# Late side halves moved into the next attention's loop, and one pair's rounding split between two engines

## The chip, the cores and the metric

The kernel runs on one core of a Trainium2 chip, in one launch. The time is device microseconds of one execution; the profile's span, from its first to its last instruction, is some two microseconds shorter. The core's engines are TensorE (PE, with its weight loads as PEld), VectorE (DVE), ScalarE (ACT), GpSimd (POOL) and SyncE (SP), which issues the DMAs.

## What is computed

Two transformer layers over 448 tokens (8 x 56, width 256): each has self attention, cross attention and a mixture of experts, with a layer norm after each. Layer 1's cross attention (here "cross attention 2") works on keys and values that are projected from the context of 12,000 rows and depend on nothing in layer 0, so that they can be computed at any earlier time. Layer 0's cross attention ("cross attention 1") quantises its operands and its probabilities. Cut to what matters:

```python
def _L0_xattn_ref(x, cond, Wq, bq, Wkv, bkv, Wp, bp):
    ...
    attn = jnp.einsum('bhqd,bhkd->bhqk', q, k)
    attn = jax.nn.softmax(attn.astype(jnp.float32), axis=-1)
    attn = _fq_unsigned(attn, axis=-1)
    out = jnp.einsum('bhqk,bhkd->bhqd', attn, v)
    ...
def _L1_xattn_ref(hidden_states, audio_tokens, attention_mask, Wq, bq, Wk, bk, Wv, bv, Wo, bo, ...):
    q = _nan_clean(proj(hs, Wq, bq, S))
    k = _nan_clean(proj(at, Wk, bk, T))
    v = _nan_clean(proj(at, Wv, bv, T))
    ...
x = _layernorm(x + _L0_attn_ref(x, ...))
x = _layernorm(x + _L0_xattn_ref(x, ctx_2048, ...))
x = _layernorm(x + _L0_ffn_ref(x, ...))
x = _layernorm(x + _L1_attn_ref(x, ...))
x = _layernorm(x + _L1_xattn_ref(x, ctx_2048, mask, ...))
x = _layernorm(x + _L1_ffn_ref(x, ...))
```

## The kernel before, in words

Six stages follow each other: self attention 1, cross attention 1, an MLP with experts, self attention 2, cross attention 2, experts. Every stage is a block in which each engine has its own instruction stream, written by hand; semaphores join them, and all engines meet at the end of a block.

**Side halves.** While cross attention 1 runs, TensorE also projects the context for cross attention 2. The context is cut into 48 units of 250 rows. A unit has four parts, the halves: two of keys (kind 0), two of values (kind 1). A half is two products in float32 over the two halves of the width (`side`, L989 to L1016; the matmuls are L1009 and L1013). Another engine adds the bias on the way from PSUM to SBUF, and SP stores the result in device memory. The first 168 halves (`EARLY_PARTS`, 42 units) go into cross attention 1's first pass, seven per step. The last 24 (`SIDE_LATE`, 6 units) go into its last pass, one per step, in the ring of PSUM banks; VectorE takes both kinds there (`take_side`, L1251 to L1277). SP loads the rows of a unit three units ahead (`load_unit`, L669) and stores the keys at L775, the values at L781.

**The loop of cross attention 1.** `TIMES` is 218 steps; `steps(T)` (L484) gives the order of the work in one step to all engines alike. In steps 0 to 191 VectorE takes maxima of scores (L1212). In steps 26 to 217 the scores are made again, four tiles of 125 keys per step for a pair of heads, and for each tile: TensorE scores it (L1028), ScalarE takes the exponential of 125 x 896 numbers (L1425), GpSimd rounds it to integers in float16 (L856), and TensorE adds the sums (`total_product`, L1040) and the products with the values (`value_product`, L1051), two tiles at a time and one step late. The tiles sit in six slots: the exponential of tile n waits until tile n - 6 is rounded and summed, the rounding until its product is done. Scores have two pairs of PSUM banks. Of the 768 tiles of eight pairs of heads, the last pair's 96 (672 to 767) are made in steps 194 to 217; steps 192 to 217 have no maxima any more and are called the last pass here.

```python
                    if n >= SLOTS:
                        act.wait_ge(s["rounded"], n - SLOTS + 1)
                        act.wait_ge(s["totals"], (n - SLOTS) // 2 + 1)
```

**Self attention 2** (L1590) makes queries, keys and values, then runs 16 groups (four heads of one pair of samples) through a software pipeline of 19 rounds. In round g, TensorE scores group g, transposes the probabilities of group g - 2, multiplies those of group g - 3 with the values, and then runs two filler products (`keep_busy`, L107) that write a bank nobody reads (`attention_tensor`, L159). 22 more fillers stand ahead of the loop. VectorE adds the mask and takes the row maximum of group g, then normalises the probabilities of group g - 1 (`attention_vector`, L193). ScalarE takes the exponentials, and copies the transposed probabilities and the output.

**SP in self attention 2** issues 8 loads for cross attention 2 (four halves of a sample, keys at L2054 and values at L2055) and then the 9 loads of the last stage's expert weights (`load_expert`, L2065), and waits for nothing. The loads are needed one and two stages later.

```python
                for n in range(4):
                    load_half(sp, k, n)
                for i in range(EXPERT_LOADS):
                    load_expert(sp, k, d, k.experts_loaded, i)
```

## Time and profile before

| | us |
|---|---|
| time, median of 3 runs | 1870.62 |
| lowest and highest of them | 1866.06 and 1872.87 |
| the profiled execution's own time | 1867.82 |
| its span in the profile | 1866.1 |
| mean granted clock of TensorE | 0.985 |

Times in the profile are microseconds from the span's start; an instruction's mean is in nanoseconds. PE is TensorE, PEld its weight loads, DVE VectorE, ACT ScalarE, POOL GpSimd, SPq SyncE's queue of DMA issues. "L856" is line 856 of the kernel. In a name such as `c_values<-c_ps` the left is written and the right is read; the shapes behind it are partitions x elements. A float32 matmul is several instructions. In the order of time, a row merges consecutive instructions of a kind (x8 means eight of them); the number in brackets is how long the engine had been idle before it and what ended that.

### The profile page before, as it was taken

The page shows a single profiled execution, that of the slowest core. Times are in us where ns is not written, and L with a number is a line of the kernel's source. Part 1 is how long each engine was busy: PE and PEld are TensorE (multiplying, and loading weights), DVE is VectorE, ACT ScalarE, POOL GpSimd, SP SyncE. Part 2 cuts the span into 40 slices and gives each one's busy share as a digit, 9 for nine tenths or more (in the row PEclk, how much of TensorE's full clock was granted, in tenths as well). Part 3 has the DMA queues.
Part 4 walks back from the last instruction along what each step waited for, and adds up shares of the span by engine and source line. Part 5 has one row for each costly group of instructions (what it writes and reads, how often), then busy time and mean ns, then how long its engine had stood idle before and what let it go on. Part 6 is the DMA issues. An engine that isn't in the chain of part 4 may idle for free. (4 is left out here: it accounts for less than half of the span.)

```text
span 1866.1 us, 42246 instructions
## 1 busy us (share of the span) xinstructions
PE 1747.8 (94%) x16477; PEld 900.9 (48%) x16477; DVE 1320.2 (71%) x2305; ACT 1131.5 (61%) x1689; POOL 969.3 (52%) x1021
## 2 busy tenths in 40 slices
PE   7989999989999999999999999999999888888898
PEld 3476788866666222222222222222333466666554
DVE  1362877787667999999999999999600364677622
ACT  2180566646633878878778887878877355565311
POOL 1010455539940888888788888888888110000000
PEclk9999999989999999999999999999999999899999
DMA  6002544457775011101110111100010262343000
GB/s 233 0 2 35 128 121 123 115 139 199 199 195 178 17 31 26 27 16 24 26 26 16 25 26 27 23 17 2 18 40 30 66 182 73 107 172 140 2 0 10
DMA packets 93732, 132.42 MB, mean 71 GB/s; under 512 B 9415, under 2 KB 83243, under 8 KB 93180
## 3 DMA queue, kind: packets, MB, share of 16 engines
q1 hardware_dynamic: 92684, 128.39, 25.4%
q8 instruction: 124, 2.03, 0.5%
q10 hardware_dynamic: 864, 1.51, 0.3%
q14 instruction: 60, 0.49, 0.1%
HBM read 89.78 MB, written 38.55 MB: 69 GB/s over the span
## 5 line engine op out<-in xcount | busy, mean ns | idle before, releaser
L1212 DVE TENSOR_REDUCE c_top<-c_ps 128x1 f32<-128x500 f32 x1344 | 815.5, 672 | 44.2 <-PE c_ps L938 37.9
L856 POOL TENSOR_SCALAR c_values<-c_values 125x896 f16<-125x896 f32 x768 | 721.5, 939 | 193.7 <-ACT c_values L1425 148.3
L1425 ACT ACTIVATE c_values<-c_ps 125x896 f32<-125x896 f32 x768 | 665.8, 917 | 173.4 <-PE c_ps L1028 158.9
L1040 PE MATMUL c_ps<-c_values,c_total 125*32 125x448 f32 x3072 | 369.9, 552 | 1.9 <-ACT c_values L1416 1.9
L938 PE MATMUL c_ps<-kx,c_qx 64*128 64x500 f16 x1152 | 285.2, 379 | 13.9 <-DVE c_top L1212 10.1
L1028 PE MATMUL c_ps<-c_qx,kx 64*125 64x448 f16 x1536 | 252.2, 366 | 0.0
L877 PE MATMUL c_ps<-shared_w,c_rows 128*125 128x256 f32 x768 | 183.1, 381 | 0.0
L1028 PEld LDWEIGHTS c_ps<-c_qx,kx 64*125 64x125 f16 x1536 | 105.3, 136 | 122.8 <-ACT c_values L1425 83.4
L877 PEld LDWEIGHTS c_ps<-shared_w,c_rows 128*125 128x125 f32 x768 | 144.9, 189 | 24.1 <-issue 0.2
L954 PE MATMUL c_ps<-kx,x_T 64*128 64x500 f16 x384 | 145.5, 379 | 3.3 <-DVE c_top L1212 3.2
L938 PEld LDWEIGHTS c_ps<-kx,c_qx 64*128 64x128 f16 x1152 | 71.8, 96 | 152.1 <-DVE c_top L1212 136.7
L1971 DVE TENSOR_SCALAR c_clipped<-c_ps,c_attend 125x896 f32<-125x896 f32 x96 | 105.9, 1144 | 43.8 <-PE c_ps L1815 43.8
L2113 POOL MEMSET f_select<- 8x1408 f32 x1 | 1.3, 1262 | 260.7 <-POOLq L1789 260.7
L1919 ACT ACTIVATE c_probs<-c_clipped 125x896 f32<-125x896 f32 x96 | 91.0, 949 | 65.1 <-DVE c_clipped L1971 52.8
L1040 PEld LDWEIGHTS c_ps<-c_values,c_total 125*32 125x32 f32 x3072 | 61.6, 108 | 112.8 <-issue 60.8
L954 PEld LDWEIGHTS c_ps<-kx,x_T 64*128 64x128 f16 x384 | 35.7, 93 | 162.4 <-DVE c_top L1212 147.8
L1051 PE MATMUL c_ps<-c_values 125*16 125x448 f16 x1536 | 107.0, 354 | 1.7 <-POOL c_values L856 1.7
L1009 PE MATMUL c_ps<-c_rows,shared_w 128*128 128x250 f32 x384 | 97.8, 390 | 8.4 <-DMA c_rows<-in_ctx_T 8.3
L1013 PE MATMUL c_ps<-shared_w,c_rows 128*125 128x256 f32 x384 | 97.3, 388 | 0.0
L1391 ACT ACTIVATE c_kback<-c_ps,c_sidebk 128x250 f32<-128x250 f32 x84 | 39.2, 466 | 95.1 <-PE c_ps L1009 95.1
L1273 DVE TENSOR_TENSOR c_halves<-c_ps,shared_rows 125x256 f32<-125x256 f32 x96 | 39.5, 421 | 80.1 <-PE c_ps L1013 77.4
L802 POOL TENSOR_TENSOR c_kback<-c_kback,c_kscale 125x512 f32<-125x512 f32 x48 | 51.6, 1075 | 84.5 <-ACT c_kback L1335 84.5
(282 smaller groups left out, 2167.2 us busy)
## 6 DMA issues: line engine op xcount, KB each, us to landing
c_rows<-in_ctx_T SPq DMA_DIRECT2D x96, 250.0 KB, 4.4
kx<-k_parts SPq DMA_DIRECT2D x192, 93.8 KB, 3.7
v<-c_halves SPq DMA_DIRECT2D x96, 132.8 KB
c_v<-v SPq DMA_DIRECT2D x16, 796.9 KB
k_parts<-c_parts SPq DMA_DIRECT2D x48, 250.0 KB, 2.6
k_T<-c_kback SPq DMA_DIRECT2D x48, 250.0 KB, 7.0
c_kT<-k_T SPq DMA_DIRECT2D x16, 750.0 KB
f_wgu<-in_f_Wgu SPq DMA_DIRECT2D x2, 1408.0 KB, 16.8
```

The source lines that it names most:

```text
L856: nc.gpsimd.tensor_scalar(probs[:, n % SLOTS], expo[:, n % SLOTS], ROUND_AT, 1.0, ALU.add, ALU.mult).then_inc(s["rounded"], 1)
L877: last = nc.tensor.matmul(bank[:, j * D:(j + 1) * D], rows[:, u % 3, c, j * KP:(j + 1) * KP], kv_w[:, c, of], start=False, stop=(c == C2 - 1),
L938: nc.tensor.matmul(ring(n)[:, 0:BLOCK], qx[of, pair, q0:q0 + 128], kx[of, pair % 2, at * BLOCK:(at + 1) * BLOCK], start=True, stop=True).t ...
L954: return nc.tensor.matmul(ring(place["mixed", T, 0])[:, 0:BLOCK], q_mixed[of, pair, :], kx[of, pair % 2, at * BLOCK:(at + 1) * BLOCK], sta ...
L1009: last = nc.tensor.matmul(bank[:, 0:UNIT], side_w[:, 0, c, half * 128:(half + 1) * 128], rows[:, a, c, :], start=(c == 0), stop=(c == C2 - 1))
L1013: last = nc.tensor.matmul(bank[0:KP, 0:D], rows[:, a, c, half * KP:(half + 1) * KP], side_w[:, 1, c, :], start=(c == 0), stop=(c == C2 - 1))
L1028: last = nc.tensor.matmul(ps[0:KP, 4 + 2 * (n % 2) + a, 0:TOKENS], kx[of, pair % 2, keys], qx[of, pair, :], start=True, stop=True)
L1040: last = nc.tensor.matmul(ps[32 * g:32 * g + 32, 3, 0:TOKENS], total[:], expo[:, n % SLOTS, g % 2, :], start=(at == 0), stop=False, skip_g ...
L1051: last = nc.tensor.matmul(ps[32 * g:32 * g + HD, 3, 0:TOKENS], v_steps[:, n % KT, h * HD:(h + 1) * HD], probs[:, n % SLOTS, g % 2, :], sta ...
L1212: nc.vector.tensor_reduce(top[:, pair % 2, tile, at:at + 1], ring(n)[:, 0:BLOCK], AX.X, ALU.max)\
L1425: nc.scalar.activation(expo[:, n % SLOTS], ps[0:KP, 4 + 2 * (n % 2):6 + 2 * (n % 2), 0:TOKENS], ACT.Exp, scale=UNSCALE, bias=LN255).then_i ...
L1971: nc.vector.tensor_scalar(clipped[:, n % CLIPPED].rearrange("p (a n) -> p a n", a=2), ps[0:KP, 2 * (n % BUFFERS):2 * (n % BUFFERS) + 2, 0: ...
```

## The change

The 24 late halves leave the last pass of cross attention 1 and go into self attention 2. There two halves stand ahead of the loop, in place of the 22 fillers, and 22 in the loop, 24 in 19 rounds, in place of the two fillers of a round; `attention_tensor` and `attention_vector` call them at the end of a round. The halves alternate between PSUM banks 6 and 7: TensorE makes a half when the one before the last has been taken. VectorE takes a round's halves one round later, after its own work. There are two buffers of rows, one of keys (both halves of a unit), and two of values. SP loads the first two units of rows ahead of the loads it had; its stores, the later loads of rows and its waits for them stand behind the expert loads. TensorE's output projection (banks 6 and 7) waits for the last half to be taken.

In the last pair of cross attention 1 (`SHARED_FROM` = 672), GpSimd rounds the even tiles only and VectorE the odd ones, with the same operation.

```diff
-def attention_tensor(nc, pe, k, s, score_operands, value_product, sc, pt, o, spare=None):
+def attention_tensor(nc, pe, k, s, score_operands, value_product, sc, pt, o, between=None):
...
-        if spare is not None:
-            keep_busy(nc, k, spare, 2)
+        if between is not None:
+            between(g)
...
+def attention_vector(nc, dve, k, s, add_term, sc, between=None):
...
+        if between is not None:
+            between(g)
...
+LATE_PARTS = 4 * SIDE_LATE
...
-    if 0 <= late < 4 * SIDE_LATE:
-        return [EARLY_PARTS + late]
     return []
...
+SHARED_FROM = (PAIRS - 1) * KT
+def pool_rounded(n):
+    return min(n, SHARED_FROM) + max(0, n - SHARED_FROM + 1) // 2
...
-        elif (what, i) == LATE_SIDE_PLACE and sides:
-            yield "side", sides.pop(0)
...
                 for n in range(PAIRS * KT):
+                    if n >= SHARED_FROM and n % 2 == 1:
+                        continue
                     pool.wait_ge(s["exp"], n + 1)
...
-                    pe.wait_ge(s["rounded"], 2 * b + 2)
+                    pe.wait_ge(s["rounded"], pool_rounded(2 * b + 2))
+                    if 2 * b >= SHARED_FROM:
+                        pe.wait_ge(s["rounded_late"], (2 * b - SHARED_FROM) // 2 + 1)
...
+                def round_late(n):
+                    dve.wait_ge(s["exp"], n + 1)
+                    if n >= SLOTS:
+                        dve.wait_ge(s["pv"], (n - SLOTS) // 2 + 1)
+                    nc.vector.tensor_scalar(probs[:, n % SLOTS], expo[:, n % SLOTS], ROUND_AT, 1.0,
+                                            ALU.add, ALU.mult).then_inc(s["rounded_late"], 1)
...
+                        elif what == "score":
+                            n = second(T) * TILES_PER_BLOCK + i
+                            if n >= SHARED_FROM and n % 2 == 1:
+                                round_late(n)
...
                     if n >= SLOTS:
-                        act.wait_ge(s["rounded"], n - SLOTS + 1)
+                        act.wait_ge(s["rounded"], pool_rounded(n - SLOTS + 1))
+                        if n - SLOTS > SHARED_FROM:
+                            act.wait_ge(s["rounded_late"], (n - SLOTS + 1 - SHARED_FROM) // 2)
...
 def layer1_attention(nc, k, d):
...
+        SIDES_FIRST, SIDE_STEPS = 2, 19
+        side_bank = lambda i: ps[:, 6 + i % 2, 0:256]
+        def sides_after(g):
+            return min(LATE_PARTS, SIDES_FIRST + (g + 1) * LATE_PARTS // SIDE_STEPS)
+        def sides_at(g):
+            return range(sides_after(g - 1) if g > 0 else SIDES_FIRST, sides_after(g))
...
             def _(sp):
+                def load_unit(m):
+                    if m >= 2:
+                        sp.wait_ge(s["side_given"], 4 * (m - 2) + 4)
+                    at = (SIDE_EARLY + m) * UNIT
+                    sp.dma_start(side_rows[:, m % 2], ctx_src[:, :, at:at + UNIT]).then_inc(side_loaded[m % 2], 16)
+                for m in range(2):
+                    load_unit(m)
                 for n in range(4):
                     load_half(sp, k, n)
                 for i in range(EXPERT_LOADS):
                     load_expert(sp, k, d, k.experts_loaded, i)
+                for part in range(LATE_PARTS):
+                    m, kind, half = part // 4, part // 2 % 2, part % 2
+                    unit = SIDE_EARLY + m
+                    if (kind, half) == (0, 0):
+                        continue
+                    sp.wait_ge(s["side_taken"], part + 1)
+                    if kind == 0:
+                        at = unit % HALF_UNITS * UNIT
+                        sp.dma_start(k.k1_T[unit // HALF_UNITS][:, :, at:at + UNIT], side_k[:])\
+                            .then_inc(s["k_stored"], 16)
+                    else:
+                        if half == 1 and m + 2 < SIDE_LATE:
+                            load_unit(m + 2)
+                        sp.dma_start(k.v1[unit // HALF_UNITS][:, unit % HALF_UNITS * 2 + half, :],
+                                     side_v[:, half].rearrange("p h e -> p (h e)")).then_inc(v_stored[half], 16)
+                sp.wait_ge(s["k_stored"], SIDE_LATE * 16)
+                for half in range(2):
+                    sp.wait_ge(v_stored[half], SIDE_LATE * 16)
...
             def _(pe):
...
-                keep_busy(nc, k, ps[:, 7, :], 22)
+                def side(part):
+                    m, kind, half = part // 4, part // 2 % 2, part % 2
+                    if part % 4 == 0:
+                        pe.wait_ge(side_loaded[m % 2], (m // 2 + 1) * 16)
+                    if part >= 2:
+                        pe.wait_ge(s["side_taken"], part - 1)
+                    for c in range(C2):
...
+                    last.then_inc(s["side_given"], 1)
+                for part in range(SIDES_FIRST):
+                    side(part)
...
-                attention_tensor(nc, pe, k, s, score_operands, value_product, sc, pt, o, ps[:, 7, :])
+                attention_tensor(nc, pe, k, s, score_operands, value_product, sc, pt, o,
+                                 lambda g: [side(part) for part in sides_at(g)])
...
+                pe.wait_ge(s["side_taken"], LATE_PARTS)
...
             def _(dve):
...
+                def take_side(part):
+                    m, kind, half = part // 4, part // 2 % 2, part % 2
+                    dve.wait_ge(s["side_given"], part + 1)
+                    if m > 0 and (kind == 1 or half == 0):
+                        dve.wait_ge(v_stored[half] if kind == 1 else s["k_stored"], 16 * m)
...
+                    last.then_inc(s["side_taken"], 1)
...
+                for part in range(SIDES_FIRST):
+                    take_side(part)
...
-                attention_vector(nc, dve, k, s, add_term, sc)
+                attention_vector(nc, dve, k, s, add_term, sc,
+                                 lambda g: [take_side(part) for part in sides_at(g - 1)] if g > 0 else None)
+                for part in range(sides_after(GROUPS - 1), LATE_PARTS):
+                    take_side(part)
```

## Rows read from the trace of the kernel before

**Rows 1.** The page's first part: busy time, share of the span, instructions.

```profile
PE 1747.8 (94%) x16477; PEld 900.9 (48%) x16477; DVE 1320.2 (71%) x2305; ACT 1131.5 (61%) x1689; POOL 969.3 (52%) x1021
```

**Rows 2.** Busy time by stretch; after the commas granted clock, DMA share, GB/s.

```profile
1200.00:1330.00 130.00, 127.99 (x1236) 36.81 (x1234) 126.95 (x213) 104.73 (x123) 111.26 (x119) 1.00 0.06 11
...
1333.00:1431.00 98.00, 98.00 (x804) 34.77 (x804) 11.35 (x28) 72.82 (x90) 79.81 (x86) 1.00 0.12 36
```

**Rows 3.** Order of time, TensorE, one step of the last pass: start, us, what.

```profile
1388.58 1.11 PE L1009 MATMUL c_ps<-c_rows,shared_w 128*128 128x250 f32 x4
1389.62 0.96 PE L1040 MATMUL c_ps<-c_values,c_total 125*32 125x448 f32 x8
...
1393.08 1.11 PE L1009 MATMUL c_ps<-c_rows,shared_w 128*128 128x250 f32 x4
```

**Rows 4.** Order of time, GpSimd and ScalarE, end of the last pass.

```profile
1442.10 12.14 POOL L856 TENSOR_SCALAR c_values<-c_values 125x896 f16<-125x896 f32 x12 [0.71 <-ACT c_values L1425]
...
1441.10 6.80 ACT L1425 ACTIVATE c_values<-c_ps 125x896 f32<-125x896 f32 x8 [1.36 <-PE c_ps L1028]
...
1450.96 0.92 ACT L1425 ACTIVATE c_values<-c_ps 125x896 f32<-125x896 f32 x1 [0.22 <-PE c_ps L1028]
```

**Rows 5.** Order of time, SP's queue, in self attention 2.

```profile
1500.02 0.36 SPq L2054 DMA_DIRECT2D c_kT<-k_T  x1
...
1503.05 8.35 SPq L2054 DMA_DIRECT2D c_kT<-k_T  x1
...
1513.12 10.17 SPq L2069 DMA_DIRECT2D f_wgu<-in_f_Wgu  x2
1523.33 12.10 SPq L2071 DMA_DIRECT2D f_sgu<-in_f_Sgu  x2
...
1544.37 7.91 SPq L2079 DMA_DIRECT2D f_wd<-in_f_Sd  x3
```

**Rows 6.** Groups by line, last pass, VectorE: busy us, mean ns, idle before.

```profile
L1267 DVE TENSOR_SCALAR c_kback<-c_ps,c_sidebk 128x250 f32<-128x250 f32 x12 | 5.7, 478 | 45.0 <-PE c_ps L1009 45.0
L1273 DVE TENSOR_TENSOR c_halves<-c_ps,shared_rows 125x256 f32<-125x256 f32 x12 | 5.1, 425 | 49.9 <-PE c_ps L1013 49.9
```

**Rows 7.** Two lines, VectorE: duration ns min/median/max, first and last start.

```profile
L126 DVE TENSOR_SCALAR x_tok<-sum,mv,rstd x24: 404/407/414, 171.1 to 1862.0; 112x256 f32<-112x256 f32 x24
...
L1971 DVE TENSOR_SCALAR c_clipped<-c_ps,c_attend x96: 1132/1143/1154, 1586.8 to 1742.9; 125x896 f32<-125x896 f32 x96
```

**Rows 8.** DMA: self attention 2, its last expert loads, last pass key stores.

```profile
q1 hardware_dynamic: 4280, 11.75, 62.8%
...
L2079 SPq DMA_DIRECT2D f_wd<-in_f_Sd x3: 430/432/6961, 1544.4 to 1551.8; - x3
...
DMA to landing us min/median/max: 4.7/5.7/10.0
...
k_T<-c_kback SPq DMA_DIRECT2D x6, 250.0 KB, 2.5
```

**Rows 9.** Order of time, self attention 2: VectorE in group 2, TensorE's last filler.

```profile
1523.10 0.62 DVE L218 TENSOR_TENSOR prob_a<-expo_a,row_a 112x448 f32<-112x448 f32 x1
...
1562.55 0.59 PE L107 MATMUL a_ps<-ident_h 128*128 128x512 f16 x2
```

**Rows 10.** Self attention 2's loop: order of time, TensorE; one group by line.

```profile
1554.27 0.59 PE L107 MATMUL a_ps<-ident_h 128*128 128x512 f16 x2
1554.70 0.95 PE L168 MATMUL a_ps<-a_kT,a_qheads 128*112 128x112 f32 x8
...
L1673 PE MATMUL a_ps<-a_v,probT_a 112*112 112x16 f32 x128 | 14.6, 246 | 5.5 <-ACT probT_a L239 5.5
```

**Rows 11.** Busy time by stretch (columns as in rows 2).

```profile
1540.00:1545.00 5.00, 4.82 (x44) 4.28 (x44) 3.33 (x8) 3.67 (x19) 0.00 (x0) 1.00 0.35 137
...
1586.00:1588.00 2.00, 0.65 (x17) 0.48 (x17) 1.21 (x2) 0.39 (x2) 0.00 (x0) 1.00 0.00 0
...
1590.00:1592.00 2.00, 0.89 (x16) 0.89 (x16) 2.00 (x2) 0.91 (x1) 0.00 (x0) 0.50 0.00 0
```

More of the change, by code:

```diff
@@ L516, in ring_places @@
                 n += 1
-            elif what in ("maxima", "fold") or what == "side" and i >= EARLY_PARTS:
+            elif what in ("maxima", "fold"):
                 at[what, i] = n
@@ L620, in layer0_cross_attention @@
         s = k.sems("c0", "side_w side_l0 side_l1 side_l2 k_given k_taken k_st0 k_st1 k_st2 v_given v_taken v_st0 v_st1 v_st2 v_st3 v_st4 side_ones qx qx_zero q_mixed kx_ones w const "
-                   "given taken placed low totals rows link scored2 exp rounded vlink pv pv_sb tail ctx ctxT ctxT_sb y "
+                   "given taken placed low totals rows link scored2 exp rounded rounded_late vlink pv pv_sb tail ctx ctxT ctxT_sb y "
                    + NORM_SEMS)
@@ L670, in load_unit @@
                     before = m - ROW_SLOTS
-                    if before >= SIDE_EARLY:
-                        sp.wait_ge(s["given"], place["side", 4 * before + 3] + 1)
-                    elif before >= 0:
+                    if before >= 0:
                         sp.wait_ge(s["v_given"], 2 * before + 2)
@@ L768, in _ @@
                             continue
-                        if part < EARLY_PARTS:
-                            sp.wait_ge(s["v_taken" if kind else "k_taken"], 2 * m + half + 1)
-                        else:
-                            sp.wait_ge(s["taken"], taken[place["side", part]][1])
+                        sp.wait_ge(s["v_taken" if kind else "k_taken"], 2 * m + half + 1)
                         if kind == 0:
@@ L777, in _ @@
                         else:
-                            if half == 1 and m + ROW_SLOTS < UNITS:
+                            if half == 1 and m + ROW_SLOTS < SIDE_EARLY:
                                 load_unit(m + ROW_SLOTS)
@@ L995, in side @@
                         pe.wait_ge(side_loaded[a], (m // ROW_SLOTS + 1) * 16)
-                    if part < EARLY_PARTS:
-                        bank, done = ps[:, 4 + 2 * kind + half, :], s["v_given" if kind else "k_given"]
-                        if m == 0 and kind == 1:
-                            pe.wait_ge(cs["placed"], UNITS)
-                        if m > 0:
-                            pe.wait_ge(s["v_taken" if kind else "k_taken"], 2 * (m - 1) + half + 1)
-                    else:
-                        n = place["side", part]
-                        bank, done = ring(n), s["given"]
-                        ring_free(n)
+                    bank, done = ps[:, 4 + 2 * kind + half, :], s["v_given" if kind else "k_given"]
+                    if m == 0 and kind == 1:
+                        pe.wait_ge(cs["placed"], UNITS)
+                    if m > 0:
+                        pe.wait_ge(s["v_taken" if kind else "k_taken"], 2 * (m - 1) + half + 1)
                     for c in range(C2):
@@ L1252, in take_side @@
                     m, kind, half = part // 4, part // 2 % 2, part % 2
[L1253 to L1277 removed]
+                    if kind == 0:
+                        return
+                    if part == 2:
+                        first_values()
+                    j = 2 * m + half
+                    dve.wait_ge(s["v_given"], j + 1)
+                    if j >= V_SLOTS:
+                        dve.wait_ge(v_stored[j % V_SLOTS], (j // V_SLOTS) * 16)
+                    nc.vector.tensor_tensor(
+                        side_v[:, j % V_SLOTS, :, 0:HD],
+                        ps[0:KP, 6 + half, 0:D].rearrange("p (h e) -> p h e", e=HD),
+                        side_bv[:].rearrange("p (h e) -> p h e", e=HD), ALU.add).then_inc(s["v_taken"], 1)
                 for T in range(TIMES):
@@ L1429, in _ @@
                     for what, i in steps(T):
-                        if what == "side" and i < EARLY_PARTS and i // 2 % 2 == 0:
+                        if what == "side" and i // 2 % 2 == 0:
                             j = 2 * (i // 4) + i % 2
```

60 lines of the change are left out of this document (30 added, 30 removed).

## The prediction

> **What bounds the kernel now.** I read the page's busy times first: TensorE is busy for 94% of the span and no other engine comes near [rows 1]. That is a mean over six stages, so I cut out the two that the change touches.
>
> In cross attention 1 the table by stage [rows 2] shows two regimes. Before 1330 us VectorE's maxima fill the time (97.7%). From 1333 us there are no maxima left: VectorE is almost idle (11.35 of 98 us) and TensorE is busy for all 98.00. That is the last pass, the 24 steps that carry the late side halves. One step on TensorE [rows 3] goes from 1388.58 to 1393.08: 4.50 us, with no gap. Its first piece is the side half: the next product starts 1.04 us after it. Without it the step is 4.50 - 1.04 = 3.46 us.
>
> The next limits stand close behind. GpSimd rounds twelve tiles in 12.14 us, 1.01 each, so 4.05 us per step of four. ScalarE does eight exponentials in 6.80 us, 0.85 each, 3.40 per step [rows 4]. So without the side halves GpSimd would bind at about 4.05; with every second tile given to VectorE it falls to 2.0 and TensorE (3.46) and ScalarE (3.40) bind together.
>
> In self attention 2 I read SP's order of time, because the change appends work to that queue. SP begins at 1500.02 with loads of halves and experts. The fourth load of keys already holds SP for 8.35 us, two of the expert loads for 10.17 together, two more for 12.10, and the last three end at 1544.37 + 7.91 = 1552.28 [rows 5]. Until then SP can issue nothing that stands behind them. Nobody waits for these loads in this stage today; after the change somebody does.
>
> **The change part by part: cross attention 1.** 24 halves leave, 24 x 1.04 = 25.0 us of TensorE. The DMAs that go with them (3 loads of rows, 6 stores of keys, 12 of values) and VectorE's reads of 0.48 and 0.42 us [rows 6] lie beside TensorE, so removing them is worth nothing here. A step that waits now and then for ScalarE loses up to 0.15 us (24 x 0.1 = 2.4 taken), as the two engines have almost the same length and only two pairs of score banks. The first two steps belong to the pair before and are still rounded by GpSimd alone; its six slots let it lag, so I take nothing off.
>
> The rounding on VectorE has no row. From below: 256 elements out of SBUF take 0.41 us; from above: 896 out of PSUM take 1.14 [rows 7]. I take 0.8, the middle; two per step are 1.6 of 3.46 us on an engine with nothing else to do, so it costs nothing. The tile of the last score is the only place where it shows: now the last exponential ends at 1450.96 + 0.92 = 1451.88, but GpSimd's rounding ends at 1442.10 + 12.14 = 1454.24 [rows 4]. VectorE would be done 0.4 to 1.1 us after the exponential: 1.3 to 2.0 earlier, 1.5 taken. The added waits for it on TensorE and ScalarE are for tiles of the step before and should be met.
> Sum: -25.0 + 2.4 - 1.5 = **-24 us**. Bounds: -27 (no waiting for ScalarE) and -20 (0.15 in each step and the first two steps at GpSimd's 4.05).
>
> **Self attention 2, the stall.** The key buffer there is single: VectorE may take the first half of unit 1's keys (part 4, the fifth half) only after the store of unit 0's keys has landed. SP issues that store behind all loads. The two new loads of rows (2 x 250 KB) go ahead of them; the queue moved 11.75 MB between 1500.0 and about 1557 (the last load is issued at 1551.8 and lands 4.7 to 5.7 later) [rows 8], 206 KB per us, so they add 500 / 206 = 2.4 us. SP is then free at 1552.3 + 2.4 = 1554.7. The store lands behind what is still queued: a store of keys alone landed in 2.5 us, the last expert loads in 4.7 to 10.0, median 5.7 [rows 8]. I take 5.3, near the second, because the store goes out behind the tail of the same queue: **1560**, with 1557.2 to 1564.7 as bounds.
>
> VectorE comes to part 4 right after group 2's probabilities, which it now finishes at 1523.10 + 0.62 = 1523.72 [rows 9]. Behind the waiting instruction on VectorE stand group 3's probabilities and every later addition of the mask; ScalarE waits for those, and TensorE stops in its fourth round at part 6, whose bank needs part 4. So the whole chain of the attention stands still for about 36 us. What is left after 1523.72 now takes until 1562.55 + 0.59, less the filler at the end, 1562.5 [rows 9]: 38.8 us. It would begin again at 1560.
>
> **Self attention 2, the loop.** After the stall TensorE has 18 halves to do, 18 x 1.04 = 18.7 us, and loses its filler, 16 pairs with 0.43 us from one's start to the next product's (1554.27 to 1554.70): 6.9 [rows 10]. That is +11.8. TensorE now waits 5.5 us in this loop for ScalarE's copies [rows 10], which can absorb some; VectorE gets 20 reads of about 0.45, 9 us, in a chain that already passes through it. Bounds +4 and +16 (everything in series, and some waits between the two), +9 taken. The other stores (5 of keys, 12 of values) and the 4 later loads of rows go into an empty queue; a key store has three halves, over 7 us, to land in 2.5, so it costs nothing; GpSimd issues nothing here and is passed by nothing.
> Clock: a standstill of 36 us lets it fall. Elsewhere, after 2 us in which TensorE was busy for 0.65, the granted clock stood at 0.50, the 1.2 GHz level [rows 11]. I take +3 for the restart, 0 to +4 as bounds.
> The two halves ahead of the loop replace 22 fillers under VectorE's masking of the queries, where TensorE waits anyway: 0. The new wait at the end of SP (last store landed) lies beside the output projection and the norm: 0; without that cover it is one landing, 2.5 us.
> New end of the loop: 1560 + 38.8 + 9 + 3 = 1610.8 against 1562.5: **+48 us**. Bounds: 1557.2 + 38.8 + 4 = 1600, +38; 1564.7 + 38.8 + 16 + 4 = 1623.5, +61.
>
> **Sum.** -24 + 48 = +24 us on the profiled execution's 1867.8: **1892 us**. The median of the runs shown is 1870.6, 2.8 above that execution and inside the runs' own spread. Bounds together: -27 + 38 = +11 (1879) and -20 + 61 = +41 (1909).
>
> **The rules weighed.** For the stall, the rows say that SP was held for up to 8.35 us by one load [rows 5]. The Trainium skill (DMA: Bandwidth & Descriptors, section "Issuing engines are not separate DMA queues") says that the time which starting a DMA takes on the sequencer is usually small beside the DMA itself. By that rule SP would be through early, and the time would be that of rival A; the rows differ, and I follow them.
>
> **The rivals.** A, faster: SP comes free before VectorE needs the store. Place: the key store of unit 0. It decides if that store lands by about 1525; it breaks even if it lands near 1536 (24 - 12 = 12 us of stall). For it: nothing else uses those transfers. Against it: 1552.28 in SP's own order of time [rows 5]. Price: no stall, only the loop, over all its rounds 24 x 1.04 less 19 x 0.43, 17 us, with a part absorbed, 12: -24 + 12 = -12, 1856.
> B, no change: the loads drain early enough that the stall is 5 to 20 us, landing between 1529 and 1544: 1860 to 1876. For it: between 1540 and 1545 the DMA engines were busy for 0.35 only [rows 11], so the queue could drain faster than it did. Against it: the same row as for A.
> C, slower still: the rounding on VectorE and on GpSimd exclude each other. Then a step has 2 x 1.01 + 2 x 1.14 = 4.30 us of rounding in series, the gain is 24 x (4.50 - 4.30) + 1.5 = 6 us, and the sum is -6 + 48 = +42, 1910. Against it: at VectorE's 0.8 the series is 3.6, hardly more than TensorE's 3.46; but no row shows the two side by side on data of SBUF, so its chance is not nothing.
> The Trainium skill (SBUF — State Buffer, section "Who interferes with whom") says that VectorE in its two-port modes and GpSimd lock each other out for a whole instruction. That is C's mechanism; no run here shows it yet.
> D: the change doesn't do what it says: the halves move, but TensorE's step stays at 4.50, filled by waits. Against it: 98.00 of 98.00 us busy [rows 2]. Price: -2 + 48, 1914.
>
> **How the numbers follow.** Forecast 0.76, A 0.07, B 0.06, C 0.07, D 0.04. About 0.5% (9.4 us) is what a measurement of this kernel can tell from no change. Forecast, C and D are slower by more: 0.87. B is the same: 0.06. A is faster: 0.07. The range leaves out A, most of B and the ends of C and D, and takes in the forecast's bounds: 1878 to 1910.
>
> **What would show it.** Right: in the last pass steps of about 3.5 us on TensorE, GpSimd at half; in self attention 2 a gap of 30 to 40 us on VectorE, released by the landing of the key store, SP free at about 1530 after correction for the 24 us saved ahead of it, no second gap of that size, and rounds of over 3 us afterwards. Wrong: no gap on VectorE beyond a few us (A), or a gap with its end far before SP's last expert load (B), or steps of over 4 us in the last pass with both roundings in turn (C).

## The result, and the profile after

The changed kernel takes 1904.76 us, the median of three runs (1902.9 to 1910.91); the ratio to the kernel before is 1.0194, with a 95% interval of 1.0162 to 1.0226. So it is slower by about 2%. The profiled execution took 1904.76 us, its span 1903.0, at a mean granted clock of 0.969 (before: 0.985).

The table cuts the two profiled spans at instructions that both kernels have: the end of the last maximum, the first VectorE instruction of each later stage, and the end of the span.

| us | before | after | forecast of the difference |
|---|---|---|---|
| up to the last maximum | 1333.2 | 1329.2 | 0 |
| last pass of cross attention 1, its output and norm | 142.2 | 117.7 | -24 |
| MLP | 24.6 | 24.7 | 0 |
| self attention 2 | 76.1 | 132.9 | +48 |
| cross attention 2 | 187.2 | 194.4 | 0 |
| experts | 102.8 | 104.1 | 0 |

Cross attention 2 has the same code in both. Over these two kernels and the experiments below that leave its loads as they are it takes 187.2 to 196.3 us, and what differs is the granted clock. Its busy times and clock, before and after:

```profile
1576.15:1763.30 187.15, 155.18 (x4792) 119.04 (x4793) 128.56 (x167) 102.39 (x125) 0.00 (x0) 0.95 0.29 105
```

```profile
1604.47:1798.90 194.43, 162.36 (x4792) 124.16 (x4793) 128.56 (x168) 102.16 (x125) 0.00 (x0) 0.91 0.28 101
```

The same 4792 matmuls keep TensorE busy for 7.2 us longer at a clock of 0.91 in place of 0.95 (the columns are named in the next view; the clock is the third number from the end). `e2_round_only`, which changes nothing behind the last pass, took 193.1 us there at 0.89, and `e3_move_only`, which moves the halves, 189.8 at 0.95. So nothing shows these 7 us to be an effect of the change. The stretch ahead of the last pass has the same code in both, too, and takes 1329.2 to 1336.9 us over all these profiles. What the change did is in two rows.

**The last pass.** The busy time by stage of the changed kernel, over the stretch that [rows 2] has:

```profile
core 0: us, PE busy (x) PEld busy (x) DVE busy (x) ACT busy (x) POOL busy (x), PEclk, DMA share, GB/s
1333.00:1431.00 98.00, 95.93 (x875) 27.51 (x872) 33.77 (x50) 87.25 (x107) 51.35 (x55) 1.00 0.01 2
```

TensorE is no longer busy for all of it (95.93 of 98.00), ScalarE has 87.25, GpSimd has fallen to 51.35 and VectorE has risen to 33.77. The order of time on TensorE, where one step runs from one product with the values (L1050) to the next [rows 3], and on ScalarE:

```profile
1387.92 0.56 PE L1050 MATMUL c_ps<-c_values 125*16 125x448 f16 x8
...
1391.57 0.56 PE L1050 MATMUL c_ps<-c_values 125*16 125x448 f16 x8
...
1395.03 0.56 PE L1050 MATMUL c_ps<-c_values 125*16 125x448 f16 x8
```

```profile
1379.32 6.99 ACT L1424 ACTIVATE c_values<-c_ps 125x896 f32<-125x896 f32 x8 [0.30 <-PE c_ps L1025]
1386.62 6.80 ACT L1424 ACTIVATE c_values<-c_ps 125x896 f32<-125x896 f32 x8 [0.31 <-PE c_ps L1025]
1393.72 6.99 ACT L1424 ACTIVATE c_values<-c_ps 125x896 f32<-125x896 f32 x8 [0.31 <-PE c_ps L1025]
```

Two steps take 7.11 us (1395.03 - 1387.92), 3.55 each, in place of 4.50. ScalarE idles 0.31 in eight exponentials: the two engines now limit each other. The two roundings (each line over all its instructions: count, and shortest, median and longest time in ns):

```profile
L1218 DVE TENSOR_SCALAR c_values<-c_values x48: 627/658/1278, 1339.8 to 1425.9; 125x896 f16<-125x896 f32 x48
```

```profile
L859 POOL TENSOR_SCALAR c_values<-c_values x55: 939/940/1190, 1332.4 to 1425.1; 125x896 f16<-125x896 f32 x55
```

At the median VectorE rounds a tile in 0.66 us, GpSimd in 0.94.

**The stall.** SP's order of time in self attention 2 (a row's second number is how long SP was held), and VectorE's around the gap, to set beside [rows 5] and [rows 9]:

```profile
1471.48 0.91 SPq L1637 DMA_DIRECT2D a_siderows<-in_ctx_T  x2
...
1475.04 10.29 SPq L2142 DMA_DIRECT2D c_kT<-k_T  x1
1485.37 1.02 SPq L2143 DMA_DIRECT2D c_v<-v  x1
1486.43 13.82 SPq L2157 DMA_DIRECT2D f_wgu<-in_f_Wgu  x2
1500.29 12.25 SPq L2159 DMA_DIRECT2D f_sgu<-in_f_Sgu  x2
...
1520.24 9.26 SPq L2167 DMA_DIRECT2D f_wd<-in_f_Sd  x3
1529.54 0.53 SPq L1653 DMA_DIRECT2D k_T<-a_sidek  x1
```

```profile
1497.37 0.62 DVE L218 TENSOR_TENSOR prob_a<-expo_a,row_a 112x448 f32<-112x448 f32 x1
1535.47 0.48 DVE L1785 TENSOR_SCALAR a_sidek<-a_ps,c_bqk 128x250 f32<-128x250 f32 x1 [37.48 <-DMA k_T<-a_sidek]
```

The store of the first unit's keys is the first thing that SP issues after the last expert load, at 1529.54, and lands 5.8 us later. VectorE has waited for it since 1497.99. The busy times during and after the gap, with the granted clock as the third number from the end of a row:

```profile
1498.00:1535.40 37.40, 0.99 (x5) 0.55 (x4) 0.00 (x0) 1.41 (x8) 0.00 (x0) 0.51 0.73 211
1535.40:1540.00 4.60, 3.99 (x16) 3.58 (x17) 0.87 (x2) 0.00 (x0) 0.00 (x0) 0.50 0.10 32
1540.00:1545.00 5.00, 3.88 (x35) 3.66 (x33) 3.22 (x8) 2.13 (x10) 0.00 (x0) 0.99 0.22 63
...
1555.00:1560.00 5.00, 3.55 (x18) 3.13 (x18) 2.17 (x6) 2.13 (x10) 0.00 (x0) 0.71 0.29 75
...
1575.00:1580.00 5.00, 5.00 (x36) 4.88 (x35) 2.48 (x6) 2.13 (x10) 0.00 (x0) 0.74 0.21 69
```

In the gap the compute engines do next to nothing: of 37.40 us TensorE is busy for 0.99 and ScalarE for 1.41. After it the clock stands at the 1.2 GHz level for 4.6 us, and dips twice more, each time as TensorE had just waited (1.45 and 1.36 us) for VectorE to take a half.

### The profile page after: what moved, and what is told of

The parts are those of the page before. It is cut to its first block and busy times, and to the rows that moved or that the text cites. A ratio compares the mean times of both kernels' runs of the same rounds, so it can differ in the third digit from the quotient of the medians.

```text
span 1903.0 us, 42262 instructions
## 1 busy us (share of the span) xinstructions
PE 1745.3 (92%) x16417; PEld 907.4 (48%) x16417; DVE 1350.6 (71%) x2354; ACT 1131.8 (59%) x1689; POOL 924.6 (49%) x973
## 5 line engine op out<-in xcount | busy, mean ns | idle before, releaser
L859 POOL TENSOR_SCALAR c_values<-c_values 125x896 f16<-125x896 f32 x720 | 676.7, 940 | 212.6 <-ACT c_values L1424 172.8
L880 PE MATMUL c_ps<-shared_w,c_rows 128*125 128x256 f32 x768 | 183.2, 381 | 0.0
L232 ACT ACTIVATE expo_a<-shift_a,row_a 112x112 f32<-112x112 f32 x128 | 48.0, 376 | 107.1 <-DVE row_a L210 107.1
L1050 PE MATMUL c_ps<-c_values 125*16 125x448 f16 x1536 | 106.8, 354 | 0.0
L1903 PE MATMUL c_ps<-c_qheads,c_kT 32*125 32x112 f32 x1536 | 73.5, 305 | 19.6 <-DVE c_clipped L2059 13.8
L1006 PE MATMUL c_ps<-c_rows,shared_w 128*128 128x250 f32 x336 | 84.4, 388 | 7.3 <-DMA c_rows<-in_ctx_T 7.3
```

The source lines that it names most:

```text
L859: nc.gpsimd.tensor_scalar(probs[:, n % SLOTS], expo[:, n % SLOTS], ROUND_AT, 1.0, ALU.add, ALU.mult).then_inc(s["rounded"], 1)
L880: last = nc.tensor.matmul(bank[:, j * D:(j + 1) * D], rows[:, u % 3, c, j * KP:(j + 1) * KP], kv_w[:, c, of], start=False, stop=(c == C2 - 1),
L1006: last = nc.tensor.matmul(bank[:, 0:UNIT], side_w[:, 0, c, half * 128:(half + 1) * 128], rows[:, a, c, :], start=(c == 0), stop=(c == C2 - 1))
L1050: last = nc.tensor.matmul(ps[32 * g:32 * g + HD, 3, 0:TOKENS], v_steps[:, n % KT, h * HD:(h + 1) * HD], probs[:, n % SLOTS, g % 2, :], sta ...
```

## The experiments

Theory: the whole loss is the first key store, late because SP issues it behind 17 loads; the last pass gains what it should. The rivals tested: the single key buffer is the cause; the volume that the DMA engines carry is the cause, whatever the queue; the rounding on VectorE costs something.

**Each half of the change alone.** On the kernel before, with only the rounding shared (`e2_round_only`):

```diff
                 for n in range(PAIRS * KT):
+                    if n >= SHARED_FROM and n % 2 == 1:
+                        continue
                     pool.wait_ge(s["exp"], n + 1)
...
```

> The kernel before, with only the rounding of the last pair shared. Theory (TensorE's step of 4.50 us binds the last pass as long as the halves are in it): only the last tile's rounding is earlier, -1.5 us, 1869, no change that can be measured. Rival (GpSimd's rounding was already part of the step): -8 us or more.

Measured: 1868.67 us, ratio 0.9998 (0.9979 to 1.0017). With the halves still in the last pass TensorE's 4.50 us bind, and a faster rounding is worth nothing that the time shows; in the profile the last pass takes 139.3 us in place of 142.2, where the earlier last tile was expected to give 1.5.

The changed kernel with all tiles rounded by GpSimd (`e3_move_only`):

```diff
-SHARED_FROM = (PAIRS - 1) * KT
+SHARED_FROM = PAIRS * KT
```

> The changed kernel, with all tiles rounded by GpSimd again. Theory (without the halves GpSimd's 4.05 us per step of four tiles binds): 22 steps x 0.5 us + 1.5 us at the end = 12 to 13 us more than the changed kernel, about 1917. Rival (TensorE and ScalarE set the step and GpSimd lags within its six slots): within 3 us of 1905.

Measured: 1912.78 us, ratio 1.0251 (1.0226 to 1.0276); the last pass takes 128.4 us in place of 117.7. Its order of time on GpSimd:

```profile
1380.01 45.75 POOL L859 TENSOR_SCALAR c_values<-c_values 125x896 f16<-125x896 f32 x45
```

45 tiles without a gap, 1.017 us each, 4.07 per step of four: GpSimd is the bound that the prediction had put at 4.05. So the sharing is worth 10.7 us, a little less than expected, and only together with the move.

The changed kernel without the 24 halves and with the fillers back (`e4_no_late_halves`); cross attention 2 then reads other units' keys and values in their place:

```diff
...
-                for part in range(SIDES_FIRST):
-                    side(part)
+                keep_busy(nc, k, ps[:, 7, :], 22)
...
```

> The changed kernel without the 24 late halves anywhere and with the fillers back in self attention 2: 24 halves of projection, their loads and stores are left out, and the last sample of cross attention 2 reads the keys and values of the one before. It prices the last pass alone. Theory: -24 us against the kernel before, 1846 (1841 to 1850), self attention 2 as long as before. Rival (part of the gain in the last pass came from another place): -28 or more, or less than -20.

Measured: 1847.53 us, ratio 0.9888 (0.9858 to 0.9919); self attention 2 takes 76.1 us, as before. The gain of the last pass is there in full, and all of the loss belongs to the halves in self attention 2.

**The loads ahead of the store.** Expert loads moved into SP's loop of cross attention 2 (`e1_loads_later`):

```diff
-                for i in range(EXPERT_LOADS):
-                    load_expert(sp, k, d, k.experts_loaded, i)
...
                     load_half(sp, k, n)
+                    if n - 4 < EXPERT_LOADS:
+                        load_expert(sp, k, d, k.experts_loaded, n - 4)
```

> The 9 expert loads leave SP's queue in self attention 2 and are issued one by one between the later loads of cross attention 2. Theory (the key store stands behind SP's loads): SP reaches the store about 15 us after the block's start, it lands when the 6.2 MB of halves ahead of it are through, near 33, and VectorE is there at 26: a gap of about 7 us instead of 37.5, and a time near 1875 us (1866 to 1882). Rival 1 (the halves themselves cost it, in TensorE's and VectorE's rounds): the gap only moves into longer rounds, above 1893. Rival 2 (one buffer of keys is too few whatever the queue does): a gap of several us at each of the five changes of unit, above 1890.

Measured: 1907.31 us, ratio 1.0187 (1.0139 to 1.0236): a miss of the theory, which had 1866 to 1882. SP's order of time, VectorE's gap, the landings of the six key stores (from the line's own view), and busy times within the gap:

```profile
1483.19 10.18 SPq L2142 DMA_DIRECT2D c_kT<-k_T  x1
1493.41 0.34 SPq L2143 DMA_DIRECT2D c_v<-v  x1
1494.91 10.66 SPq L1651 DMA_DIRECT2D k_T<-a_sidek  x1
```

```profile
1528.17 0.48 DVE L1783 TENSOR_SCALAR a_sidek<-a_ps,c_bqk 128x250 f32<-128x250 f32 x1 [23.18 <-DMA k_T<-a_sidek]
```

```profile
DMA to landing us min/median/max: 2.5/2.7/33.2
```

```profile
1508.00:1512.00 4.00, 0.00 (x0) 0.00 (x0) 0.00 (x0) 0.00 (x0) 0.00 (x0) 0.50 0.32 118
1512.00:1516.00 4.00, 0.00 (x0) 0.00 (x0) 0.00 (x0) 0.00 (x0) 0.00 (x0) 0.50 0.32 119
```

With no expert load ahead of it the store still landed 33.2 us after its issue, behind the loads of the four halves alone, while the DMA engines' share (the number before the last) stood at 0.32. The gap is shorter by 14.3 us (37.5 - 23.2) and not by the 30 expected. The theory had "issued late"; the runs show "issued early and carried late" as well. And with a share of 0.32 it is not the volume of all 16 engines either. The loads that moved away cost time in their new place: cross attention 2 took 204.0 us.

A share of 0.32 is 5 of 16. The Trainium skill (DMA: Bandwidth & Descriptors, section "Why a DMA increments its semaphore by 16 and not by 1") says that a transfer is spread over the largest number of engines up to 16 that divides the slowest dimension of both its sides; a value half has 125 partitions, which makes 5. The trace agrees: of the six stretches of 4 us from 1500 to 1524 four have a share of 0.31 to 0.33. In the two others, 0.45 and 0.48, the DMA record has 176 packets of 1000 bytes: 11 of 16 of the 256 packets of the key store, and then of the load of rows behind it. The other 80 of each come in bursts from 1520.5 to 1529.4, as the last value packets (6528 bytes each) end at 1526.8. So the store's share on 11 engines passed at 1506.2 to 1507.0, and its share on the 5 waited for the value loads. The next two kernels cut each value load in two:

```diff
-    sp.dma_start(v[:, parity, tiles].rearrange("p t h e -> p t (h e)"), k.v1[n]).then_inc(k.half_loaded[n % 4], 16)
+    for of in (slice(0, 112), slice(112, KP)):
+        sp.dma_start(v[of, parity, tiles].rearrange("p t h e -> p t (h e)"), k.v1[n, of])\
+            .then_inc(k.half_loaded[n % 4], 16)
```

> e1_loads_later (expert loads in cross attention 2) with each value load of a half, 125 partitions, cut into two of 112 and 13 partitions. In e1_loads_later the first key store landed 33.2 us after its issue, while the DMA engines' share stood at 0.31 to 0.33, about 5 of 16. Theory (a transfer of 125 partitions goes over 5 of the 16 engines only, and the store waits behind the value loads on those 5): the share stays over 0.6 until the loads are done, the store lands by 1505 (within 12 us of its issue), the gap falls from 23.2 to 2 to 8 us, self attention 2 from 120.0 to 99 to 106, and the kernel to 1887 to 1895 us. Rival (the volume of the four halves, 6.2 MB, is what the store waits for, however it is spread): the gap stays at 18 to 23 us and the kernel at 1903 to 1909. The Trainium skill, DMA: Bandwidth & Descriptors, section Why a DMA increments its semaphore by 16 and not by 1, is where the theory has the 5 from: 125 is divided by 5, 112 by 16.

> The changed kernel with the value loads cut into 112 and 13 partitions, and nothing else: the expert loads stay ahead of the side stores. Theory (two causes one behind the other, the five engines and then the volume): with all 16 engines in use the 12.5 MB are through in 45 to 50 us in place of 60, the key store lands near 1520, the gap falls from 37.5 to 20 to 28 us, self attention 2 to 116 to 124 and the kernel to 1888 to 1896. Rival (the volume and SP's order are all of it): gap 35 to 38, kernel 1902 to 1908.

Measured: `e6_later_and_split` 1913.31 us, ratio 1.0201 (1.0146 to 1.0255); `e7_split_only` 1915.17 us, 1.0227 (1.0184 to 1.027). VectorE's gap, first of the one, then of the other:

```profile
1505.62 0.48 DVE L1783 TENSOR_SCALAR a_sidek<-a_ps,c_bqk 128x250 f32<-128x250 f32 x1 [6.97 <-DMA k_T<-a_sidek]
```

```profile
1524.68 0.48 DVE L1785 TENSOR_SCALAR a_sidek<-a_ps,c_bqk 128x250 f32<-128x250 f32 x1 [22.77 <-DMA k_T<-a_sidek]
```

With the split the DMA share is 0.99 to 1.06 from 1477 to 1501 us in `e6_later_and_split`, and the last value packets end 32 us after the stage's start, in `e1_loads_later` 47.5. In self attention 2 the theory holds: gaps of 7.0 and 22.8 us, stage times of 103.7 (from 120.0) and 119.5 us (from 132.9), all inside what it expected; only the first store of `e6_later_and_split` took longer to land than the 12 us expected, 17.8 in place of 33.2. So the value loads' five engines make 14.7 of the gap's 37.5 us (37.5 - 22.8), and of the rest the expert loads 15.8 (22.8 - 7.0); taken away in the other order they are worth 16.2 and 14.3. The whole time is a miss in both, because cross attention 2, which loads 12 more halves in the same way, became slower: 229.9 and 214.2 us (see the last section).

**The queue.** The stores and the four later loads of rows issued by GpSimd, which is idle there and has a queue of its own (q0 in the profile, with 4.19 MB); SP keeps its 17 loads where they were (`e5_stores_by_gpsimd`; only the stores of keys are shown):

```diff
-                        sp.dma_start(k.k1_T[unit // HALF_UNITS][:, :, at:at + UNIT], side_k[:])\
+                        nc.gpsimd.dma_start(k.k1_T[unit // HALF_UNITS][:, :, at:at + UNIT], side_k[:])\
                             .then_inc(s["k_stored"], 16)
...
```

> The changed kernel with the 18 stores of the side loop and the four later row loads issued by GpSimd, on a queue of its own, while the loads of halves and experts stay on SP where they were. Theory (the first key store is late because it stands in SP's queue behind the loads): the store is issued within 2 us of VectorE's second half, lands 3 to 10 us later, VectorE's gap of 37.5 us becomes 5 to 10, self attention 2 takes 100 to 106 us in place of 132.9, and the kernel 1872 to 1880 us. Rival (the DMA engines themselves are full of the loads' packets, so that a second queue gets no further): the store is issued as early, but lands 20 us or more after its issue; self attention 2 stays at 120 to 133 and the kernel at 1892 to 1905. The Trainium skill, DMA: Bandwidth & Descriptors, section Issuing engines are not separate DMA queues, speaks for the rival.

Measured: 1865.4 us, ratio 0.996 (0.9937 to 0.9983). SP's last loads, GpSimd's first store, the one gap that VectorE has on a store, and the landings of the six key stores:

```profile
1506.82 14.07 SPq L2166 DMA_DIRECT2D f_sgu<-in_f_Sgu  x2
...
1532.75 10.80 SPq L2174 DMA_DIRECT2D f_wd<-in_f_Sd  x3
```

```profile
1493.12 0.96 POOL L1689 DMA_DIRECT2D k_T<-a_sidek  x1 [7.89 <-issue]
```

```profile
1516.81 0.48 DVE L1793 TENSOR_SCALAR a_sidek<-a_ps,c_bqk 128x250 f32<-128x250 f32 x1 [3.88 <-DMA k_T<-a_sidek]
```

```profile
DMA to landing us min/median/max: 2.6/6.9/10.3
```

SP is still busy with the same loads until 1543.6, and the stores land among them in at most 10.3 us. One gap of 3.9 us is left, at the third unit. Self attention 2 takes 98.5 us in place of 132.9, a little less than the theory expected, and the time lies 7 us under its 1872 to 1880. So it is the place behind SP's loads, in issue and in the queue, that holds the store back; the loads on the DMA engines alone do not. The same with the split value loads (`e8_gpsimd_and_split`):

> Both: the stores issued by GpSimd as in e5_stores_by_gpsimd, and the value loads cut as in e7_split_only. Theory of the queue: the gap is 1 to 6 us, self attention 2 takes 96 to 102 us, the kernel 1866 to 1874. Rival of the full engines: the gap is that of e7_split_only less 5 us at most, and the kernel 1885 to 1895. That the last pass takes 117.7 us as in the changed kernel is common to both. For the question whether any version beats the kernel before: 1858 or less would.

Measured: 1898.52 us, ratio 1.0122 (1.0079 to 1.0165). Self attention 2 takes 100.2 us with a gap of 3.0, as the theory of the queue has it; the whole time misses it again by cross attention 2, 217.8 us.

**The buffer.** The changed kernel with a second key buffer, and the stores still on SP (`e12_two_buffers`):

```diff
+        side_keys = (o_T[:, :, 0:UNIT], side_k[:])
...
-                    if m > 0 and (kind == 1 or half == 0):
-                        dve.wait_ge(v_stored[half] if kind == 1 else s["k_stored"], 16 * m)
+                    if kind == 1 and m > 0:
+                        dve.wait_ge(v_stored[half], 16 * m)
+                    if kind == 0 and half == 0 and m > 1:
+                        dve.wait_ge(s["k_stored"], 16 * (m - 1))
...
```

> The changed kernel with a second key buffer (the tile of the transposed output, free until the stage's end) and nothing else: all stores stay in SP's queue behind the loads. Theory (SP's queue, not the single buffer, is the cause): VectorE passes the second unit's key halves, then stops two halves later at the second unit's first value half, whose buffer waits for the value store that stands behind the same loads; the gap of 37.5 us becomes 30 to 36 us on the value buffer, self attention 2 stays at 127 to 133 us, the kernel at 1899 to 1906. Rival (one key buffer is the cause, as the wait on the key store reads): the gap is gone or under 10 us, self attention 2 takes 95 to 105 us, the kernel 1867 to 1878.

Measured: 1897.53 us, ratio 1.0153 (1.0128 to 1.0178). VectorE and TensorE after the pass through the second unit's keys:

```profile
1545.28 0.42 DVE L1794 TENSOR_TENSOR a_sidev<-a_ps,shared_rows 125x256 f32<-125x256 f32 x1 [38.74 <-DMA v<-a_sidev]
```

```profile
1545.85 2.04 PE L1718 MATMUL a_ps<-a_siderows,shared_w 128*128 128x250 f32 x4 [34.63 <-DMA a_siderows<-in_ctx_T]
```

The gap stands two halves later on the value store, 38.7 us long where 30 to 36 were expected, and TensorE waits beside it for the third unit's rows, which SP also issues behind the loads. Self attention 2 takes 134.8 us (127 to 133 expected; the profiled execution took 1912.93 us, and the median is 1.5 us under its range). The rival of the single key buffer is out: the wait is named after the key store only because that comes first.

**What is left, and versions a little ahead of both.** From `e5_stores_by_gpsimd`: fillers in TensorE's wait ahead of the loop, a second key buffer, and both.

```diff
+                keep_busy(nc, k, ps[:, 7, :], 15)
                 for part in range(SIDES_FIRST):
                     side(part)
```

> e5_stores_by_gpsimd with 15 of the 22 removed fillers put back ahead of the first two halves, where PE waits 3.4 us for VectorE's query heads and then runs at a clock of 0.50 to 1495. Theory (the clock fell because PE was idle there): the clock stays at 1.00 in 1488 to 1495 (as counted in that run), self attention 2 takes 95 to 97 us in place of 98.5, the kernel is 1.5 to 3.5 us faster than e5_stores_by_gpsimd, 1862 to 1864 beside its 1865.4. Rival (the fillers hold up the halves or the clock falls all the same): 98 to 100 us, 1865 to 1868.

> e5_stores_by_gpsimd with the second key buffer. There one gap on the key store was left (3.9 us, at the third unit) and a clock of 0.50 to 0.57 behind it for some 8 us. Theory: both go; 3.9 us and 2 to 4 us of half-speed work less, self attention 2 takes 90 to 93 us in place of 98.5 and the kernel 1857 to 1860. Rival (the next store, of a value half, is late in its place): a gap of 2 to 4 us on the value buffer, self attention 2 95 to 99 us, the kernel 1862 to 1866.

> Both of these with e5_stores_by_gpsimd: the candidate for a kernel that beats the one before. If the two savings add, self attention 2 takes 87 to 91 us and the kernel 1854 to 1858, a ratio of 0.990 to 0.994 to the kernel before; if they overlap, or cross attention 2's spread of some 7 us between runs covers them, 1858 to 1864.

Measured: `e9_gpsimd_and_fill` 1864.41 us, ratio 0.9978 (0.9961 to 0.9996); `e10_gpsimd_two_buffers` 1866.17 us, 0.9992 (0.9976 to 1.0008); `e11_gpsimd_fill_two` 1861.6 us, 0.9974 (0.9958 to 0.999). In the profiles self attention 2 takes 92.5, 92.3 and 90.0 us (these executions took 1865.42, 1860.55 and 1859.7 us, that of `e5_stores_by_gpsimd` 1873.82). The clock with the fillers missing, and with them:

```profile
1490.00:1495.00 5.00, 5.00 (x21) 4.48 (x20) 1.87 (x4) 1.59 (x8) 0.96 (x1) 0.50 0.56 174
```

```profile
1490.00:1495.00 5.00, 4.45 (x34) 3.88 (x33) 4.48 (x11) 3.96 (x21) 1.56 (x2) 1.00 0.61 188
```

The fillers hold the clock at the 2.4 GHz level where the loop begins, and more work is done in the same 5 us. The stage became as short as expected, or shorter, in all three. The whole time did not follow: `e9_gpsimd_and_fill` lies between its theory and its rival, `e10_gpsimd_two_buffers` is 6 us above what its theory expected, `e11_gpsimd_fill_two` lies in the second of its two cases, and by the intervals these four versions can't be told apart. What holds is that three of the four are faster than the kernel before by 0.2 to 0.4%, less than the 0.5% named in the prediction.

## Why the prediction came out as it did

The sign and the place of the loss were right; two terms of the sum were too small, one was put at nothing for a reason that did not hold, and one reason was wrong though its number was near.

- **Last pass, -24:** measured -24.5. TensorE and ScalarE bind together, and VectorE's rounding, taken at 0.8 us between 0.41 and 1.14, takes 0.66. That it is worth nothing alone and 10.7 us with the move follows from the 4.50 and the 4.05 of the prediction.
- **The place of the stall:** right, the second unit's first key half. That its length came out near, 37.5 us where 36.3 follows from the steps, is in part luck: the landing was 4.0 us later than forecast, but VectorE also came to its wait 2.8 us later, 26.5 us after the stage's start (1497.99 - 1471.48) and not 23.7.
- **The two halves ahead of the loop, put at 0:** without the 22 fillers TensorE idled there for 3.42 us, and from 1485.5 to 1492.2 us, where it was busy for 5.86 of 6.70 us, the clock stood at the 1.2 GHz level. This and the first halves' own work go into the 2.8 us. They cost nothing here, because the stall covers them.
- **The landing, 60 us after the block's start:** measured 64.0 (1535.47 - 1471.48). SP came free 58.0 us after the start where 54.7 was forecast: without the two loads of rows it was 52.3 before, and 53.4 in `e4_no_late_halves`, so they cost more than the 2.4 us that their bytes gave. The landing behind it took 5.8 us where 5.3 was taken.
- **Why the queue is slow:** the prediction put bytes over time, 206 KB per us, as if that were a rate of the queue. It is a mean of transfers on 16 engines and of value loads on 5; that showed only when the expert loads were moved, and it is why 23.2 us of the gap stayed. Rival B's argument, that a share of 0.35 lets the queue drain faster than it did, pointed at this and was put aside; about half of that share, 0.17, is value packets.
- **The rest of the stage, +9 for the loop and +3 for the clock:** from the end of the gap to the end of the stage it takes 69.0 us (1604.47 - 1535.47), before 52.4 from the matching point: +16.6. This is inside the bounds but 4.6 above what was taken. What the profile shows there: TensorE waits 1.6 us until key halves and 3.2 until value halves are taken, in the rounds that have two (0.9 in sum) and most of it in the rounds right behind them (3.9), and the clock stands at its lower level three times, not once.
- **Sum:** self attention 2 cost 56.8 us, not 48 (bounds 38 to 61). The rest of the way from 1892 to 1904.76 is cross attention 2, 7.2 us longer at a lower clock and without a cause in the change, and 1.3 us of experts, less 4 us ahead of the last pass: these partly cancel, and the forecast had none of them.
- **The rivals:** A, no stall, is out in the change as made; `e5_stores_by_gpsimd` gave its price: with 3.9 us of stall left it is 1865, against A's 1856. By the rule weighed in the prediction (the Trainium skill, DMA: Bandwidth & Descriptors, section "Issuing engines are not separate DMA queues"), starting the stores on another engine saves only a little time on the sequencer. The transfers do interleave, as it says: with GpSimd as the issuer a key store lands in 6.9 us at the median, where it took 2.7 alone. But the time saved was 34 us of stage, and SP's time is not all of it: in `e1_loads_later` SP issued the store 15.6 us after the stage's start and 23.2 us of the gap were left, behind loads of the same queue. C, the two roundings excluding each other, has one trace: the first tile of VectorE, which met GpSimd's run of six, took 1278 ns, and one of GpSimd's took 1190. That fits the lock that the prediction cites from the Trainium skill (SBUF — State Buffer, section "Who interferes with whom"): VectorE began 0.80 us before the end of GpSimd's tile and took 0.65 longer than its shortest, and GpSimd's next began 0.40 before VectorE's end and took 0.25 longer. All others kept to 0.66 and 0.94: 41 of VectorE's tiles begin only 0.18 us before the end of one of GpSimd's, and take 0.66 in place of 0.63. D is out.

## What to carry to other kernels

Before a store with a waiter is appended to a queue, look at what that queue has been given already, even if nobody waits for it: time it to the landing of the last transfer, and ask for each transfer over how many engines it goes. A wait names the buffer that comes first, so test the queue and the buffer apart: a second buffer moved the gap, a second queue cut it from 37.5 to 3.9 us. Work moved to a stage where TensorE idles takes the place of fillers, too, and what those did for the clock is lost where the new work leaves a gap: here that was worth 6 us of the stage (98.5 to 92.5), though no difference that the whole time shows.

## What was not expected of the hardware

Splitting the value loads made their transfer use more engines and cross attention 2 slower by 20 to 26 us. The order of time on TensorE there, first of `e5_stores_by_gpsimd`, then of `e8_gpsimd_and_split`:

```profile
1606.67 0.29 PE L1941 MATMUL c_ps<-c_probs,c_v 125*17 125x56 f32 x7 [1.79 <-issue]
1616.13 0.69 PE L1941 MATMUL c_ps<-c_probs,c_v 125*17 125x56 f32 x40 [0.61 <-issue]
...
1645.49 1.12 PE L1941 MATMUL c_ps<-c_probs,c_v 125*17 125x56 f32 x35 [0.39 <-issue]
```

```profile
1610.81 0.39 PE L1941 MATMUL c_ps<-c_probs,c_v 125*17 125x56 f32 x7 [3.66 <-issue]
1624.08 1.14 PE L1941 MATMUL c_ps<-c_probs,c_v 125*17 125x56 f32 x40 [1.72 <-issue]
...
1660.01 1.12 PE L1941 MATMUL c_ps<-c_probs,c_v 125*17 125x56 f32 x35 [3.41 <-issue]
```

TensorE stops inside runs of equal matmuls that wait for nothing the profile shows, at the same instructions in both kernels (7, 40 and 35 before a run's end), and for 1.1 to 3.0 us longer with the split loads. In all of cross attention 2 such stops (those of over 0.15 us) take 10.8 us in the first and 27.1 in the second. The DMA record says what ends them. The profile lists queues of a kind "instruction" (here q8, with packets of 16,384 bytes), and but for one stop of 0.74 us at the start of each, every stop of both kernels ends 1.2 to 1.6 us after such a packet. So TensorE waited for its code. In `e8_gpsimd_and_split` seven stops are longer than 2 us; there the packet starts only 0.4 us before TensorE runs out, or up to 0.9 us after it, and in the 3 us ahead of the packet SP's queue kept 0.62 to 1.0 of the 16 engines busy. In `e1_loads_later`, where expert loads were added to this stage, its two longest stops, 4.56 and 4.23 us, follow a share of 1.0. That the packet starts late because the loads now fill engines that five-engine loads had left free fits this, but no experiment changed the code's transfers alone, so it stays an argument.

The stops are not the whole difference of 23.5 us. Busy times and clock of this stage, in the same order:

```profile
1573.25:1767.50 194.25, 162.49 (x4791) 123.98 (x4792) 128.49 (x167) 102.30 (x125) 0.00 (x0) 0.91 0.28 101
```

```profile
1577.10:1794.90 217.80, 172.31 (x4792) 134.25 (x4793) 128.61 (x167) 102.06 (x125) 0.00 (x0) 0.84 0.30 90
```

TensorE is busy for 9.8 us longer with the same matmuls, at a clock of 0.84 in place of 0.91. Of the eight falls of the clock in the second kernel's stage five begin inside one of the seven long stops.
